# A fused graph layer with residual norms: the drain by stages, half-size first one-hots, biases as columns, and filler matmuls on the tensor engine

**Profile.** One profiled execution on the slowest core, in us unless ns is written; L12 is line 12 of the kernel. 1 busy time (PEld: TensorE's weight loads), 2 busy tenths in 40 slices (PEclk: granted clock), 3 DMA queues, 4 the chain that ended last, 5 costly groups with the idle time before them and its releaser, 6 DMA issues.

```text
span 450.9 us, 14655 instructions
## 1 busy us (share of the span) xinstructions
PE 401.9 (89%) x5423; PEld 360.2 (80%) x5423; DVE 379.0 (84%) x714; ACT 310.2 (69%) x929; POOL 46.9 (10%) x75
## 2 busy tenths in 40 slices
PE   0579899897899959999999999999999999999933
PEld 0348676685677749999999999999999999999822
DVE  2788999899999999998988989898888898896143
ACT  1476969998899914656767777777667666767721
POOL 5454000000000049700000000000000000000000
PEclk9988989999999979999999999999999999999955
DMA  5373389888878000000000000000000000000000
GB/s 128 97 258 119 116 244 304 298 227 268 312 228 268 35 0 1 3 3 1 7 6 9 6 8 13 6 7 9 7 7 7 7 7 7 7 7 9 10 7 18
DMA packets 31289, 34.74 MB, mean 77 GB/s; under 512 B 4566, under 2 KB 31232, under 8 KB 31232
## 3 DMA queue, kind: packets, MB, share of 16 engines
q1 hardware_dynamic: 28000, 33.63, 24.0%
q10 hardware_dynamic: 2400, 0.06, 0.3%
q0 software_dynamic: 832, 0.24, 0.3%
HBM read 32.33 MB, written 1.60 MB: 75 GB/s over the span
## 4 chain that ended last, share of the span: by engine, by line
PE 73%; DVE 15%; DMA 4%; issue 4%; SPq 2%; ACT 1%; DVEq 0%
PE bank L1132 33%; PE bank L1122 16%; PE bank L1067 7%; PE bank L1053 3%; DVE arena L801 3%; PE bank L1176 3%; DMA arena<-in_edge_attr 3%; DVE arena L792 3%; PE bank L1141 2%; PE bank L1173 1%; PE bank L1153 1%; PE bank L1174 1%; DVE rank_all L787 1%; PE bank L1171 1%; DMA dst_all<-in_dst 1%
## 5 line engine op out<-in xcount | busy, mean ns | idle before, releaser
L1132 PE MATMUL bank<-arena,x_sb 125*128 125x125 f32 x1250 | 160.4, 279 | 0.0
L1132 PEld LDWEIGHTS bank<-arena,x_sb 125*128 125x128 f32 x1250 | 147.2, 192 | 2.7
L587 ACT ACTIVATE arena<-bank 125x500 f32<-125x500 f32 (+1 forms) x175 | 94.4, 546 | 69.3 <-PE bank L1122 37.3
L843 DVE TENSOR_TENSOR arena<-arena,records 128x3328 f16<-128x3328 f16 x50 | 95.3, 1908 | 0.3 <-issue 0.3
L1122 PE MATMUL bank<-arena 128*128 128x125 f16 x1300 | 85.2, 220 | 4.0 <-DVE arena L843 4.0
L1122 PEld LDWEIGHTS bank<-arena 128*128 128x128 f16 x1300 | 79.7, 99 | 4.7 <-issue 4.1
L522 ACT ACTIVATE arena<-number,lo_now 128x96 f32<-128x96 f32 (+2 forms) x300 | 76.4, 340 | 0.9
L1067 PE MATMUL bank<-arena 128*32 128x128 f32 x1800 | 59.4, 287 | 1.7 <-issue 1.3
L1067 PEld LDWEIGHTS bank<-arena 128*32 128x32 f32 x1800 | 51.1, 116 | 5.6 <-issue 3.2
L838 DVE TENSOR_TENSOR arena<-records,node_no 128x3328 f16<-128x3328 f16 x25 | 48.4, 1935 | 3.9 <-issue 3.3
L834 DVE TENSOR_TENSOR arena<-records,node_no 128x3328 f16<-128x3328 f16 x25 | 47.8, 1913 | 0.4 <-ACT records L550 0.4
(11 more groups left out here) (145 smaller groups left out, 471.8 us busy)
## 6 DMA issues: line engine op xcount, KB each, us to landing
arena<-in_edge_attr SPq DMA_DIRECT2D x25, 1152.0 KB, 8.1
x_sb<-in_x SPq DMA_DIRECT2D x5, 312.5 KB
out<-result SPq DMA_DIRECT2D x25, 62.5 KB
src_rows<-in_src SPq DMA_DIRECT2D x24, 9.0 KB
w_rows<-in_edge_weight POOLq DMA_DIRECT2D x20, 9.0 KB, 3.3
dst_rows<-in_dst SPq DMA_DIRECT2D x18, 9.0 KB
dst_all<-in_dst SPq DMA_DIRECT2D x1, 207.5 KB
w_sb<-in_L_gnn_W SPq DMA_DIRECT2D x2, 64.0 KB
```

The costliest lines, as they stand in the source:

```text
L587: nc.scalar.activation(adj[k][:, 0:n], adj_ps[k][0:W, 0:n], ACT.Copy).then_inc(s["adj"], 1)
L843: TT(by_pairs(weighted[p][k]), by_pairs(src1h), from_records(b, 2 + k), ALU.mult).then_inc(s["weighted"], 1)
L1132: i = MM(agg0_ps[p][:, 0:W], x_sb[:, slot, :], adj[ORDER[p][q]][:, c * W:(c + 1) * W], start=(slot == 0), stop=(slot == TILES - 1))
```

**Timings so far.**

| | us |
|---|---|
| median of three runs | 452.72 |
| profiled execution, whole | 452.65 |
| its span | 450.9 |
| TensorE busy in the span | 401.9 (89%) |
| VectorE busy in the span | 379.0 (84%) |
| TensorE busy in 215 to 425 us, the steady tiles | 210.00 of 210.00, granted clock 1.00 |
| VectorE busy in 215 to 425 us | 177.98 |
| L1122, the blocks: 1300 matmuls | 85.2 |
| L1132, times x: 1250 matmuls | 160.4 |
| L1053, 18 matmuls of the last window, at 158.58 | 1.00 |

**Reference program.**

```python
# 3125 nodes, 53125 edges (dst sorted), 128 features, u has 16 values
def layernorm(x): ...                       # (x - mean) / sqrt(var + 1e-5)
agg0 = segment_sum(x[dst] * edge_weight[:, None], src)
x1   = layernorm(x + agg0 @ W0)
agg1 = segment_sum(edge_attr, dst)
h = layernorm(relu(concat([x1, agg1, u]) @ W1 + b1)) * g1 + be1
h = layernorm(relu(h @ W2 + b2)) * g2 + be2
out = layernorm(x1 + h @ W3 + b3)
```

**Modification.** The four steps after the last tile become a drain with a semaphore for each stage and operation, banks of its own for each stage, and an order in which the stage that tile 24 is in goes first; the results that wait on nothing of tile 24 (transposes of the older tiles) go ahead of the last batch. The one-hots of tiles 0 and 1 are made in two parts of 13 slots, the slot of a tile's own edges moves from the last place to the first, and tile 0 takes its batches by threes. The bias rows are made as columns, split into three bf16 parts on GpSimd while the windows still run, and turned into rows by matmuls with an identity; before, they were made, and split by GpSimd at 384 elements a row, between the halves. In three places TensorE gets matmuls of constants of 256 columns, whose results nobody reads.

```diff
+HALVES = ((0, SLOTS // 2), (SLOTS // 2, SLOTS))
...
-        u_col = sb("u_col", [D_U, 1])
-        u_rep = sb("u_rep", [D_U + 1, SPLIT])
-        b2_sb, b3_sb = sb("b2_sb", [1, D]), sb("b3_sb", [1, D])
+        u_one = sb("u_one", [D_U + 1, 1])
         g1_sb, be1_sb, g2_sb, be2_sb = (sb(n, [D, 1]) for n in ("g1_sb", "be1_sb", "g2_sb", "be2_sb"))
 
 
-        row = sb("row", [SPLIT, 3 * D])
-        row_rest = [sb(f"row_rest{i}", [SPLIT, 3 * D]) for i in range(SPLIT - 1)]
-        row_part = [sb(f"row_part{i}", [SPLIT, 3 * D], BF16) for i in range(SPLIT)]
-        row_own = [sb(f"row_own{i}", [SPLIT, 3 * D], BF16) for i in range(SPLIT)]
-        row_sum = sb("row_sum", [SPLIT, 3 * D], BF16)
+        bias = [sb(f"bias{i}", [D, 3]) for i in range(SPLIT)]
+        bias_part, ident_bf = sb("bias_part", [D, SPLIT, 3], BF16), sb("ident_bf", [P, P], BF16)
...
+        drain_turn_ps = [None] + [banks[k][:, 0:W] for k in (7, 6, 4)]
+        drain_ps = [banks[k][0:W, 0:D] for k in (5, 0, 1, 2)]
...
+        def made(b, n=1):
+
+            return n * (b + 1 + min(b + 1, len(HALVES))) if isinstance(b, int) else (b + 1 + len(HALVES)) * n
...
-            pool.wait_ge(s["row"], 1)
-            rest, n = row, 0
+            pool.wait_ge(s["bias"], 1)
...
+                if isinstance(g, int) and g == PART_ENDS[-2]:
+                    act.wait_ge(s["bias_mm"], 1)
+                    nc.scalar.activation(bias[0][:, 0:1], bias_ps, ACT.Copy).then_inc(s["bias"], 1)
...
+            tile_steps(act, tile, TILES)
+
+            def take_own(r):
+                if r == 0:
+                    act.wait_ge(s["layer_mm"], TILES - 1)
+                else:
+                    act.wait_ge(d_mm[1], r)
+                nc.scalar.activation(agg1_own[:], cols(agg1, TILES - 2 + r), ACT.Copy).then_inc(s["agg1_own"], 1)
+
+            def take_turned(k, r):
+                act.wait_ge(d_turn_mm[k], r + 1)
+                if r == 0:
+                    act.wait_ge(s["layer_mm"], TILES - 1)
+                else:
+                    act.wait_ge(d_mm[k], r)
+                if k == 1:
+                    i = nc.scalar.activation(turned[:, 0, :], drain_turn_ps[1], ACT.Copy)
+                else:
+                    gamma, beta = ((g1_sb, be1_sb), (g2_sb, be2_sb))[k - 2]
+                    i = nc.scalar.activation(turned[:, k - 1, :], drain_turn_ps[k], ACT.Identity, scale=gamma[:, 0:1],
+                                             bias=beta[:, 0:1])
+                i.then_inc(d_turned[k], 1)
...
+            take_own(0)
+            take_turned(1, 0)
+            act.wait_ge(s["agg_mm"], BATCHES * TILES)
+            nc.scalar.activation(agg0_t[:], agg0_ps[(TILES - 1) % 2][:, 0:W], ACT.Copy, scale=1.0 / W_SCALE) \
+                .then_inc(s["agg0"], 1)
+            take_turned(2, 0)
+            take_turned(3, 0)
+            keep_normed(0)
+            relu(1, 0)
+            relu(2, 0)
+            root(0, 0)
+            take_own(1)
+
+            take_turned(1, 1)
+            for k in (1, 2, 3):
+                root(k, 0)
+            relu(1, 1)
+            take_turned(2, 1)
+            take_turned(3, 1)
+            root(1, 1)
+            keep_normed(1)
+            relu(2, 1)
+
+            take_turned(2, 2)
+            for k in (2, 3):
+                root(k, 1)
+            relu(2, 2)
+            take_turned(3, 2)
+            root(2, 2)
+
+            take_turned(3, 3)
+            root(3, 2)
+            root(3, 3)
...
+            def target_one_hot(b, p, at=ALL):
...
-            target_one_hot(0, 0)
-            source_one_hot(0)
-            weigh(0, 0, 0)
+            target_one_hot(0, 0, HALVES[0])
+            source_one_hot(0, HALVES[0])
+            weigh(0, 0, 0, HALVES[0])
...
-            weigh(0, 0, 1)
+            weigh(0, 0, 1, HALVES[0])
+            target_one_hot(0, 0, HALVES[1])
+            source_one_hot(0, HALVES[1])
+            for k in range(PARTS):
+                weigh(0, 0, k, HALVES[1])
...
+                if halved:
+                    for at in HALVES:
+                        source_one_hot(1, at)
+                        target_one_hot(1, 1, at)
+                        for k in range(PARTS):
+                            weigh(1, 1, k, at)
+                elif more:
...
+            add(0, 0)
+            moments([0], 0)
+            combine([0], 0)
+            add(3, 0)
+            moments([3, 1, 2], 0)
+            invert([0], 0)
+            norm([0], 0)
+            combine([1, 2, 3], 0)
+            invert([1, 2, 3], 0)
+            norm([1, 2, 3], 0)
+            for r in (1, 2):
+                moments([r], r)
+                combine([r], r)
+                invert([r], r)
+                norm([r], r)
+                add(3, r)
+                moments(range(r + 1, STAGES), r)
+                combine(range(r + 1, STAGES), r)
+                invert(range(r + 1, STAGES), r)
+                norm(range(r + 1, STAGES), r)
+            add(3, 3)
+            moments([3], 3)
+            combine([3], 3)
+            invert([3], 3)
+            norm([3], 3)
...
+            def keep_warm(n, to):
+                for _ in range(n):
+                    MM(to[:, 0:2 * P], ident16[:], rank_no[:].rearrange("p r c -> p (r c)"), start=True, stop=True)
...
+            pe.wait_ge(s["rank_no"], 1)
+            keep_warm(18, rec_ps[1])
             sum_threes(0, 0)
             count_ranks(0, 0)
+            keep_warm(16, rec_ps[1])
...
+                    MM(bias_ps, w1u_sb[:], u_one[:], start=True, stop=True).then_inc(s["bias_mm"], 1)
...
+            pe.wait_ge(s["bias_part"], 2 * SPLIT - 1)
+            pe.wait_ge(s["ones_bf"], 2)
+            for k in range(3):
+                i = MM(row_ps[:, k * D:(k + 1) * D], bias_part[:, :, k], ident_bf[:], start=True, stop=True)
+            i.then_inc(s["row_mm"], 1)
             pe.wait_ge(s["agg1"], TILES)
-            pe.wait_ge(s["weights_in"], 16 * n_weights)
-            pe.wait_ge(s["u_rep"], 2)
-            MM(row_ps[:, 0:D], u_rep[:], w1u_sb[:], start=True, stop=True)
-            MM(row_ps[:, D:2 * D], ones[0:1, 0:SPLIT], b2_sb[:], start=True, stop=True)
-            MM(row_ps[:, 2 * D:3 * D], ones[0:1, 0:SPLIT], b3_sb[:], start=True, stop=True).then_inc(s["row_mm"], 1)
-            pe.wait_ge(s["cover"], 3)
-            MM(flag_ps[:, 0:2], ones[:], cover[:], start=True, stop=True).then_inc(s["cover_sum"], 1)
+            keep_warm(12, base_ps[0])
...
+                if b == 0:
+                    for q in range(0, BATCHES, 3):
+                        for k in range(q, min(q + 3, BATCHES)):
+                            blocks(k)
+                        for k in range(q, min(q + 3, BATCHES - 1)):
+                            aggregate(0, 0, k)
+                    return
...
+                        if b == TILES - 1 and q == BATCHES - 2:
+                            for k in (1, 2, 3):
+                                turn_back(k, 0)
...
+            def turn_back(k, r):
+                if r == 0:
+                    pe.wait_ge(s["normed"], TILES - 1)
+                    pe.wait_ge(s["turned"], TILES - 2)
+                    pe.wait_ge(s["relu"], TILES - 2)
+                    pe.wait_ge(s["agg0"], TILES - 1)
+                else:
+                    pe.wait_ge(d_normed[k - 1], r)
+                    pe.wait_ge(d_turned[k], r)
+                nc.tensor.transpose(drain_turn_ps[k], normed[:, k - 1, :], ident[0:W, 0:W]).then_inc(d_turn_mm[k], 1)
...
+            def layer(k, r):
+                if k == 0:
+                    pe.wait_ge(s["sums"], TILES - 1)
+                    pe.wait_ge(s["agg0"], TILES)
+                    i = MM(drain_ps[0], agg0_t[:], w0_sb[:], start=True, stop=True)
+                else:
+                    pe.wait_ge(d_turned[k], r + 1)
+                    i = MM(drain_ps[k], turned[:, k - 1, :], (w1x_sb, w2_sb, w3_sb)[k - 1][:], start=False, stop=(k > 1))
+                    if k == 1:
+                        pe.wait_ge(s["agg1_own"], TILES - 1 + r)
+                        i = MM(drain_ps[1], agg1_own[:], w1a_sb[:], start=False, stop=True)
+                i.then_inc(d_mm[k], 1)
+
+            for b in range(TILES):
+                tile(b, b % 2, True, 0, min(b, STAGES))
+            for k in (1, 2, 3):
+                start_with_row(k, 0)
+            for k in (1, 0, 2, 3):
+                layer(k, 0)
+            keep_warm(12, banks[3])
+            for r in range(1, STAGES):
+                turn_back(r, r)
+                start_with_row(r, r)
+                keep_warm(2, banks[3])
+                layer(r, r)
+                for k in range(r + 1, STAGES):
+                    turn_back(k, r)
+                    start_with_row(k, r)
+                for k in range(r + 1, STAGES):
+                    layer(k, r)
+                if r < STAGES - 1:
+                    keep_warm(10, banks[3])
```

(183 more changed lines are left out.)

56 lines of the change are left out of this document (27 added, 29 removed).

**Outcome.** Run time went down by 1.3%.

The kernel after took 447.44 us (median; 446.65 to 448.06), the kernel before, run beside it, 452.99 us. The ratio is 0.9868, with a 95% interval of 0.9822 to 0.9914. The forecast was 441.2 us, with a range of 437.5 to 446.0: the direction is right, and the time lies outside the range.

A forecast was written before the change was run, and what follows sets the result against it. TensorE was taken to bound the tiles, busy from 215 to 425 us. Gains of 4.7 us between the halves, 6.4 in the end and 0.4 at the head made 11.5 us less: 441.2 us, range 437.5 to 446.0.

The forecast's parts named there:

- the column biases: Between the halves: bias rows made as columns leave the path and cost nothing.
- a bias matmul that waits in the windows: Edge windows: it waits for its weights and holds up the ring of loads, giving 455 us; chance of slower 0.03.
- Earlier start between the halves: Between the halves and first tiles: TensorE starts tile 0 sooner and at full clock, 4.7 us gained in sum.
- the clock: First matmuls of tile 0: filler matmuls and a shorter gap keep TensorE at full clock, worth 1.7 us.
- a stall: Ahead of tiles 1 or 2: TensorE may wait, as VectorE still owes one-hots; 0.5 us taken off.
- The start itself: Tile 0: after four half-size operations (3.8 us) and the flag (0.4), TensorE starts near 164.4, some 3.5 us earlier.
- The head: First window: warm, it would be about 1.5 us shorter, but VectorE and feature loads limit windows; 0.4 us counted.
- The drain: After the last tile: its own stage goes first, saving 1.5 plus 4.9, 6.4 us.
- an earlier first residual sum: After the copy of the last sums: the first stretch falls from 2.8 to 1.3 us, 1.5 us gained.
- shorter passages: First to last residual sum: three passages of 4.4, 4.2 and 3.9 us, 12.5 instead of 17.4, 4.9 gained.
- the fillers save a few tenths: In the passages after the last tile: filler matmuls save a few tenths of a microsecond of matmul time.

**Why the forecast gain was more than twice the measured one.**

**The main cause of the shortfall: the column biases were taken to cost nothing, and they cost 4 us.** The forecast was 441.2 us, 437.5 to 446.0, and the kernel took 447.44. It said that the bias rows, once they are made as columns during the windows, leave the path. That step of the forecast failed: they did leave the path between the halves, but entered the one through the edge windows. Their matmul was placed behind window 16 on TensorE, and the copy of its result in ScalarE's list for window 16. ScalarE normally works one window ahead of TensorE. Waiting for that matmul it idled 5.09 us and lost its lead, so that window 19 started 9.10 us after window 18 instead of 5.12. With the matmul issued one window earlier and nothing else changed, the step was 5.12 us again and the kernel took 443.35 us, inside the range. The change as it stands is faster than the kernel before mainly by its drain. The Trainium skill, page "PSUM — Partial Sum Buffer", section "Engine vs sequencer instructions", says that the queue of ScalarE is strictly first in, first out. By that rule one instruction waiting for a late matmul holds all that stands behind it, though they need nothing of it; the trace agrees, with 5.09 us of idle time ahead of a copy of 0.17 us. The forecast named a bias matmul that waits in the windows as the way to a slower kernel, but blamed late weights, and gave it almost no chance.

**Earlier start between the halves: sized too high.** The half-size one-hots let TensorE start sooner on tile 0. The forecast had 3.5 us for that start, 1.7 for the clock and 0.5 off for a stall, 4.7 us in sum. Measured were 2.98 us for the start, 1.42 for tile 0, and 1.93 lost in tile 1: 2.47 us. The largest miss here is the stall, 1.93 us where 0.5 was taken. A tile keeps TensorE busy for about 10 us, and VectorE needs 7.5 us for its four one-hot operations, so VectorE catches up later; but it has done almost nothing ahead when TensorE starts, since the halves save it no work. With the early bias matmul, and VectorE's four weighings of tile 1 cut from 13 slots to 1 each, tile 1 took 9.13 us instead of 11.14. With the early bias matmul and the one-hots made in parts of 25 and 1 slots, nearly whole, tile 0 started 2.75 us later and ran 2.53 us longer, and the end of tile 1 came only 3.27 us later. An earlier start is worth only what VectorE's list leaves of it.

**The start itself** was 0.5 us short, and not by the one-hots: the four half-size operations with the flag between them took 4.23 us (163.90 to 168.13), where the forecast had 4.2. But TensorE began 0.66 us behind the last of them, and 0.15 us in the kernel before (167.78 to 167.93), as with the nearly whole one-hots (166.40 to 166.55). In all four kernels with half-size one-hots TensorE began 1.50 to 1.62 us behind the write of the flag, against 1.98 in the kernel before. So it is likely that the branch on the flag held TensorE here, which the forecast counted on VectorE alone. No row shows that branch on TensorE, and no run moved the flag, so this stays open.

**The head.** The forecast counted 0.4 us for a start at full clock. Window 1 did start 0.77 us sooner (29.26 against 30.03), and 0.14 was left at window 18. In a kernel without fillers it started at 30.02. How much of this reaches the end can't be read from these runs: in three kernels that are alike up to there (one profiled execution each), the last copy into `records` started at 159.48, 158.77 and 157.62 us. One of them spent 8.48 us from window 9 to window 10, where another took 4.66; the one wait of TensorE in that window that ended on a feature load is 2.2 us long. That load timing sets the difference is likely, and no run tests it.

**The drain was right in size and partly in reason.** The drain was to run the last tile's own stage first. Forecast were 1.5 us from an earlier first residual sum and 4.9 from shorter passages, and 1.63 and 4.91 were measured. From one stage of the last tile to the next it took 4.21, 4.39 and 3.86 us, forecast as 4.4, 4.2 and 3.9. That the new order and its separate signals carry this is argued from the chain; only the fillers were taken out by a run, and not the order. That the fillers save a few tenths there is wrong: without any, and with the early bias matmul, the passages took 11.88 us instead of 12.46, though at half the clock at their end, since with fillers ten of them, 1.09 us, stood ahead of a transpose. Between the halves the fillers shortened tile 0 by 1.34 us, which the wait for VectorE in tile 1 took back. In all, the kernel without fillers took 443.36 us and the one with them 443.35, both with the early bias matmul.

**Why the range missed it.** The three errors, 4.2 us in the windows (0.4 forecast as gain, 3.84 lost), 2.2 between the halves and 0.3 in tile 24 (where three transposes of the older tiles, 0.48 us, now stand ahead of the last batch), less 0.1 in the drain, make the 6.6 us between the forecast gain of 11.5 and the 4.9 by which the span fell. The range reached 4.8 us above the forecast: the loss in the windows alone stays within that, and the one between the halves on top of it does not.

**What to carry to other kernels.**

Before work is moved "off the path" into another engine's list, ask how far ahead that engine runs and whether the result it will wait for is issued before its place in the list: a copy of 0.17 us cost 4 us here, and one window earlier it was free. When a start is moved up, look for the engine that feeds the next two steps: where its work isn't less, it hands the gain back. Filler matmuls belong only where they end before the next real one is due; in this drain, with more fillers than the gap held, the kept clock cost 0.6 us more than it gave.

**What the runs showed of the hardware that was not expected.**

- Many of VectorE's one-hots ran slower beside GpSimd. In the kernel before, GpSimd split the bias rows from 164.17 to 188.87 us, in operations of up to 4.59 us. Of the eleven full-size operations that VectorE began from 165.88 to 188.03, seven took 2.00 to 2.59 us and the other four 1.88 to 1.90; together the seven were 2.8 us longer than at the 1.89 us that the same operation takes with GpSimd at rest. The Trainium skill, page "GPSIMD Engine Reference", section "1. Specifications", names a contention with VectorE where the latter has two SBUF inputs, as here. The trace agrees for the seven, and four beside the same work were not slowed. In the kernel after, GpSimd is at rest there and no such operation took over 1.96 us. No run moved GpSimd's work alone, so the cause is likely and not shown; if it is this, the column biases have a side gain for VectorE.
- The granted clock was worth little in the drain, where chains of small operations rule: the drain without fillers, with a granted clock of 0.62 and 0.50 in its stretches, was 0.58 us shorter than the one at 1.00 with them, though a pair of float32 matmuls in it took 0.80 us instead of 0.48.
- The same instructions in the windows end up to 1.9 us apart from kernel to kernel (157.62 to 159.48), more than the warm head gains.
